# Gate products of a group issued behind the turning of the probabilities instead of in front of it

## The chip, the cores and the metric

One Trainium2 chip, all 8 cores. Each core computes one of the eight sequences of the batch (2048 rows of 512 numbers); the weights are the same for all. The metric is the device time in microseconds (us) of the slowest core. TensorE is PE in the profile, VectorE is DVE, ScalarE is ACT, GpSimd is POOL, SyncE (which issues nearly all transfers here) is SP.

## The reference

A block with two residual steps, `x = x + attention(layernorm(x))` and `x = x + ffn(layernorm(x))`. The attention mixes two kinds per head (16 heads of 32):

```python
local  = window attention over the last 128 rows            # softmax(q k^T) v, per head
remote = attention of each row over 64 pooled chunks, projected with rout_w + rout_b
gate   = sigmoid(local @ gl_w + remote_h @ gr_w)             # one number for each row and head
mixed  = gate * local + (1.0 - gate) * remote_h
out    = mixed @ out_w + out_b
```

The feed-forward step is one 512 x 512 product with a weight rounded to 4 bits plus a product of rank 16. The change concerns the products under `gate`.

## The kernel before

The 2048 rows are worked on in 8 groups of 256 rows (two tiles of 128). A loop body runs for the groups -1 to 6, and a separate order written out by hand (`last`) for group 7 and what remains. In a body each engine runs through 8 steps; a step stands for one tile and one chunk of 4 heads (128 channels) of the window attention. Every engine has its own program in that order, and semaphores join them. On TensorE a step is:

- `scores(g, s)`: the products of q and k of this step, into the banks `ps_prev` and `ps_own` (L556, L559, L564);
- the work of `between[s]`: the large products of this group and of its neighbours, into four banks used in a fixed ring (`wide`): q and k of the next group (`qk`, L542), values, the remote part, the gates, the projection and the feed-forward product;
- `turn` of the step two back: four transposes of the normalised probabilities into `ps_pt` (L573);
- `attend` of the step three back: 8 products (16 records) of the turned probabilities with the values into `ps_loc` (L588).

A product with all 128 columns of the array appears in the trace as `128*128`, one that uses the array as four parts of 32 columns as `128*32`. `attend` and `gates` are of the second kind; `qk`, `turn`, `scores` and the others of step 3 use all columns (scores `96*128`).

At step 3 of the bodies 1 to 6, `gates(g, 0)` and `gates(g, 1)` compute the sums under the sigmoid for the two tiles of group g-1: 4 products with `gate_l` on the local part and 4 with `gate_r` on the remote part for a tile (L744); fp32 products have two records each, so the trace lists 8 and 8. They wait for `loc_out` (ScalarE has copied `ps_loc` to `loc`, L975), for `rem_out` (the remote part, L967) and for their bank of the ring. `gates` does nothing in body 0.

What follows the gates: ScalarE at step 3 takes the exponentials of step 2 (`exps`, L893), then `gates` (a tanh L985 and a scaled copy L987 for each tile), then copies `qk(g, 2)` out (L921), then at step 4 takes the scores (`take_prev`, L884), the 16 instructions of the remote attention's exponentials (L948), and the exponentials of step 3. VectorE makes the low half of the gates (`gate_parts`, L1565) at the end of step 3, and inverts the sums of the exponentials (`invert`, L1465), masks the turned probabilities (`part`, L1472 and L1473, semaphore `pt_out`), merges the scores (`combine`, L1456 and L1460) in each step. At step 5 it also does `finish(g, 0)` (L1633), which completes a stored tile. TensorE spreads the gates over the channels (`gate_rows`, L754) in step 4.

SyncE issues in this order in each body: the transposes of x (L458), the load of x (L430), the residual (L451), the transposes of y, twelve copies to `q_st` (L475), the store of the tile that `finish(g, 0)` made (L493), twelve copies to `k_st` (L475), the second store. `scores` of step 0 of the next group waits until all of `q_st` and `k_st` have landed. `turn` waits for `norm_done` (GpSimd has normalised that step, L1217) and for `pt_out` of the step before. `attend` of step 0 waits for `pt_out` and for the same `loc_out` as the gates of the second tile.

Of the kernel before, what the change touches and what calls it, by code (L numbers as in the profile page):

```python
# [88 lines left out]
def preln_block(nc, x, qkv_w, qkv_b, rq_w, rq_b, rkv_w, rkv_b, rout_w, rout_b, out_w, out_b, gl_w, gr_w,  # L89
# [11 lines left out]
    with ExitStack() as ctx:  # L101
# [212 lines left out]
        def after(eng, s, n):  # L314

            if n > 0:
                eng.wait_ge(s, n)

        def is_group(g):
            return 0 <= g < NG  # L320

        def steps_of(g, p, s, back):

            n = s - back
            return (g, p, n) if n >= 0 else (g - 1, 1 - p, n + STEPS)
# [11 lines left out]
        def ring_bank(g, kind, n=0):  # L337

            return wide[ring_at[kind, n, g + OFFSET[kind]] % BANKS]

        def ring_free(pe, g, kind, n=0):

            at = ring_at[kind, n, g + OFFSET[kind]] - BANKS
            if at >= 0:
                before, m, group = ring_uses[at]
                since = NG - Y_BY_PE if before == "yt" else 0
                pe.wait_ge(RING_OUT[before], PER_GROUP[before] * (group - since) + m + 1)
# [4 lines left out]
        def ring_done(mm, kind):  # L352
            mm.then_inc(RING_MM[kind], 1)
# [158 lines left out]
        def _(pe):  # L512
# [13 lines left out]
            def turn_tops(n):  # L526

                pe.wait_ge(amax_done, n + 1)
                pe.transpose(ps_pt[:, 0:P], amax[:], ident[:]).then_inc(tops_turned, 1)
# [8 lines left out]
            def three(outp, lhs, rhs, n):  # L538

                terms = [(k, a, b) for k in range(n) for a, b in ((0, 0), (0, 1), (1, 0))]  # L540
                for t, (k, a, b) in enumerate(terms):
                    mm = pe.matmul(outp, lhs(a, k), rhs(b, k), start=(t == 0), stop=(t == len(terms) - 1))  # L542
                return mm
# [56 lines left out]
            def turn_x(g, j):  # L600

                if g + 1 < X_BY_PE:
                    after(pe, xlo, GT_TILES * (g + 1) + j + 1)
                    ring_free(pe, g, "xt", j)
                    turn_rows(g, xs, "xt", j)

            def pool_rows(g):

                if is_group(g + 1):
                    after(pe, xlo, GT_TILES * (g + 2))  # L610
                    ring_free(pe, g, "pool")
                    for j in range(GT_TILES):
                        for k in range(KC):
                            for part in range(2):
                                mm = pe.matmul(ring_bank(g, "pool")[:, k * GC + j * TC:k * GC + j * TC + TC],
                                               xs[:, j, part, k * P:k * P + P], pool16[:],
                                               start=(part == 0), stop=(part == 1))
                    ring_done(mm, "pool")

            def qk(g, n):  # L620

                q = 1 - g % 2
                if is_group(g + 1):
                    if g == -1:
                        pe.wait_ge(low_done["qk", n], 1)
                    if g + 1 < X_BY_PE:
                        after(pe, xtr_out, GT_TILES * (g + 2))
                    else:
                        for j in range(GT_TILES):
                            after(pe, x_turned[j], 16 * (g + 2 - X_BY_PE))  # L630
                    ring_free(pe, g, "qk", n)
                    dst = ring_bank(g, "qk", n)
                    for u in range(2):
                        f = (2 * n + u) * P
                        mm = three(dst[:, u * GTOK:u * GTOK + GTOK], lambda s, k: wqk[:, s, k, f:f + P],
                                   lambda s, k: xT[:, q, s, k, :], KC)
                    ring_done(mm, "qk")
# [12 lines left out]
            def values(g, j):  # L650

                p = g % 2
                if is_group(g):
                    if g == 0:
                        pe.wait_ge(low_done["v", 0], 1)
                    ring_free(pe, g, "v", j)
                    mm = three(ring_bank(g, "v", j)[:], lambda s, k: xT[:, p, s, k, j * P:j * P + P],
                               lambda s, k: wv[:, s, k, :], KC)
                    ring_done(mm, "v")

            def latent_scores(g):

                if is_group(g):
                    after(pe, rq_out, g + 1)
                    after(pe, rk_out, g + 1)
                    ring_free(pe, g, "ls")
                    for j in range(GT_TILES):
                        mm = pe.matmul(ring_bank(g, "ls")[:, j * LH * LAT:(j + 1) * LH * LAT], rqT[:, j * P:j * P + P],  # L668
                                       rk_bd[:].rearrange("p h l -> p (h l)"), start=True, stop=True)
                    ring_done(mm, "ls")  # L670
# [53 lines left out]
            def latent_v_turn(g):  # L724

                if is_group(g):
                    after(pe, rk_out, g + 1)
                    ring_free(pe, g, "vt")
                    ring_done(pe.transpose(ring_bank(g, "vt")[:, 0:P], rvT[:].rearrange("p t l -> p (t l)"), ident[:]),
                              "vt")  # L730

            def gates(g, j):

                q = 1 - g % 2
                if is_group(g - 1):
                    if g == 1:
                        pe.wait_ge(gate_w_done, 1)
                    after(pe, loc_out, GT_TILES * (g - 1) + j + 1)
                    after(pe, rem_out, 2 * g)
                    ring_free(pe, g, "gate", j)  # L740
                    t = slice(j * P, j * P + P)
                    for side, w in enumerate((gate_l, gate_r)):
                        for n in range(NC):
                            mm = pe.matmul(ring_bank(g, "gate", j)[HD * n:HD * n + HD, 0:P], w[:],  # L744
                                           rem[:, n, t] if side else loc[:, q, n, t], start=(side == 0), stop=(side == 1))
                    ring_done(mm, "gate")
# [46 lines left out]
            def body(g, p):  # L793


                between = [
                    lambda: (turn_x(g, 0), turn_x(g, 1), pool_rows(g), values(g, 0)),
                    lambda: (latent_scores(g), latent_v_turn(g), qk(g, 0), latent_kv(g)),
                    lambda: (remote(g, 0), remote(g, 1), qk(g, 1)),
                    lambda: (qk(g, 2), gates(g, 0), gates(g, 1)),  # L800
                    lambda: (qk(g, 3), gate_rows(g, 0), gate_rows(g, 1)),
                    lambda: (values(g, 1), ffn(g, 0), latent_turn(g)),
                    lambda: (rq(g), ffn(g, 1), latent_out(g)),
                    lambda: (project(g, 0), project(g, 1)),
                ]
                if g == -1:
                    pe.wait_ge(ident_done, 2)
                    pe.wait_ge(dve_consts, 1)
                    turn_x(g, 0), turn_x(g, 1), pool_rows(g)
                    turn_tops(0), spread_tops(0)  # L810
                    qk(g, 0), qk(g, 1), qk(g, 2)
                    turn_tops(1), spread_tops(1)
                    qk(g, 3)
                    turn_a()
                    a_times_b(0), a_times_b(1)

                    pe.wait_ge(ab_copied, 1)
                    a_times_b(2), a_times_b(3)
                    latent_kv(g), rq(g)
                    return  # L820
                if g == 0:

                    pe.wait_ge(consts, CONSTS)
                    pe.wait_ge(ab_copied, KC)

                    between[0](), between[1]()
                    turn_tops(2)
                for s in range(STEPS):
                    scores(g, p, s)
                    if (g, s) == (0, 0):  # L830
                        spread_tops(2)
                    if g or s > 1:
                        between[s]()
                    for act_on, back in ((turn, 2), (attend, 3)):
                        at = steps_of(g, p, s, back)
                        if is_group(at[0]):
                            act_on(*at)

            def last(g):
# [15 lines left out]
                turn_y(g + 2, 1), ffn(g + 2, 0), ffn(g + 2, 1)  # L855

            run(body, last)

        @block.scalar
# [876 lines left out]
```

## Time and profile before

| | |
|---|---|
| median of 3 runs | 454.37 us (452.94 to 454.77) |
| the profiled execution | span of the slowest core (5) 454.4 us; the other cores 444.8 to 452.8 us |
| TensorE busy | 401.3 us, 88% |
| VectorE busy | 388.6 us, 86% |
| ScalarE busy | 320.3 us, 70% |
| GpSimd busy | 291.7 us, 64% |

For the profiled execution the profile gives the span from the first to the last instruction, 454.4 us, which lies within 0.1 us of the median; no separate device time of it is listed. The engines' shares are means over stages: the start-up with its weights up to about 110 us, the bodies 1 to 6, and the hand-ordered end from about 378 us. A TensorE record's end is modelled, since products overlap, so differences between starts are used below.

### The profile page before, as it was taken

How to read it: one execution, taken by the hardware profiler on the slowest of the kernel's cores; microseconds unless marked ns; L12 is line 12 of the kernel's file. 1: busy time of each engine (PE TensorE's matmuls, PEld its weight loads, DVE VectorE, ACT ScalarE, POOL GpSimd, SP SyncE). 2: the span in 40 equal slices, each digit the busy share in tenths (PEclk: the TensorE clock that was granted, in tenths of full speed). 3: DMA queues.
4: the chain of work that ended last, by engine and by line, in shares of the span. 5: the costliest groups of instructions: out<-in, count | busy, mean ns of one | idle time of the engine just before them, and what ended most of it. 6: DMA issues, size and time to landing. Idle time of an engine off the chain costs nothing.

```text
span 454.4 us, 11726 instructions; the slowest of 8 cores (444.8 to 454.4 us)
## 1 busy us (share of the span) xinstructions
PE 401.3 (88%) x4234; PEld 275.5 (61%) x4234; DVE 388.6 (86%) x834; ACT 320.3 (70%) x992; POOL 291.7 (64%) x282
## 2 busy tenths in 40 slices
PE   0384989688988999999999999999999999899785
PEld 0273578357855886578647865786578655645432
DVE  4788959989999999899989998999998869979652
ACT  1454749988996698569856986589748965997411
POOL 3983204654877777577756785668756755846872
PEclk9997688969999999999999999999999999989799
DMA  6978401353025321872246123622343232000201
GB/s 175 289 75 269 111 2 28 78 71 107 13 60 126 108 50 46 150 130 43 53 122 154 40 60 84 175 48 71 83 128 48 71 94 71 2 2 1 92 25 69
DMA packets 45897, 38.95 MB, mean 86 GB/s; under 512 B 29888, under 2 KB 30912, under 8 KB 45840
## 3 DMA queue, kind: packets, MB, share of 16 engines
q1 hardware_dynamic: 43872, 38.03, 34.3%
q8 instruction: 34, 0.56, 0.6%
q0 software_dynamic: 416, 0.17, 0.3%
q14 instruction: 23, 0.19, 0.2%
q10 hardware_dynamic: 1552, 0.01, 0.2%
HBM read 15.64 MB, written 4.19 MB: 44 GB/s over the span
## 4 chain that ended last, share of the span: by engine, by line
PE 71%; ACT 12%; DVE 9%; issue 4%; DMA 3%; POOL 0%; SPq 0%; DVEq 0%; ACTq 0%
PE wide L542 45%; PE ps_loc L588 6%; PE ps_pt L573 6%; ACT prob L893 4%; PE ps_prev L556 3%; DMA stage<-L_attn_qkv_w 3%; PE ps_own L564 2%; PE wide L744 2%; PE wide L668 1%; DVE prob_t L1473 1%; ACT lat_s L948 1%; ACT prob L884 1%; DVE prob L1456 1%; PE wide L691 1%; ACT qk_f L921 1%
## 5 line engine op out<-in xcount | busy, mean ns | idle before, releaser
L893 ACT ACTIVATE prob<-prob,ebias,scales 128x128 f32<-128x128 f32 x256 | 123.3, 483 | 2.1
L1217 POOL TENSOR_TENSOR prob<-prob,pinv 128x512 f32<-128x512 f32 x64 | 66.7, 1042 | 81.6 <-DVE pinv L1465 81.6
L542 PE MATMUL wide<-xT,wqk 128*128 128x256 f16 x768 | 94.7, 283 | 4.3 <-DVE wqk L397 4.1
L542 PEld LDWEIGHTS wide<-xT,wqk 128*128 128x128 f16 x768 | 77.3, 102 | 16.0 <-DVE wqk L397 4.1
L884 ACT ACTIVATE prob<-ps_prev 128x512 f32<-128x512 f32 x60 | 35.3, 588 | 47.7 <-PE ps_prev L559 47.7
L1149 POOL TENSOR_TENSOR qk_s<-qk_f,qk_s 128x512 f16<-128x512 f32 x32 | 38.2, 1194 | 31.8 <-DVE qk_s L1547 31.7
L1456 DVE COPY_PREDICATED prob<-own_mask,ps_own 128x512 f32<-128x512 int32 x64 | 46.8, 731 | 6.5 <-ACT prob L884 4.6
L1472 DVE TENSOR_TENSOR prob_t<-ps_pt,prev_t 128x512 f32<-128x512 f32 x64 | 43.0, 671 | 7.7 <-PE ps_pt L573 7.7
L893 ACT ACTIVATION_READ_ACCUMULATOR prob<-prob,ebias,scales 128x1 f32 x256 | 47.9, 187 | 0.0
L542 PE MATMUL wide<-wffn,yT 128*128 128x512 f16 x192 | 47.6, 402 | 0.0
L1460 DVE TENSOR_REDUCE negm<-prob 128x4 f32<-128x512 f32 x64 | 43.9, 686 | 2.2
L542 PE MATMUL wide<-wv,xT 128*128 128x512 f16 x192 | 44.1, 379 | 0.0
L588 PE MATMUL ps_loc<-prob_t,vals 128*32 128x128 f32 x1024 | 41.8, 283 | 2.1 <-DVE prob_t L1473 2.1
L921 ACT ACTIVATE qk_f<-wide,qkv_bias,scales 128x256 f32<-128x256 f32 x64 | 32.2, 551 | 16.3 <-PE wide L542 16.3
L1473 DVE TENSOR_TENSOR prob_t<-ps_pt,own_t 128x512 f32<-128x512 f32 x64 | 43.5, 680 | 0.0
L542 PE MATMUL wide<-wout,mT 128*128 128x512 f16 x192 | 42.9, 379 | 0.0
L573 PE MATMUL ps_pt<-ident,prob 128*128 128x128 f32 x256 | 40.9, 284 | 2.3 <-DVE prob_t L1473 1.7
L573 PEld LDWEIGHTS ps_pt<-ident,prob 128*128 128x128 f32 x256 | 30.0, 145 | 11.0 <-issue 4.5
L542 PEld LDWEIGHTS wide<-wffn,yT 128*128 128x128 f16 x192 | 19.4, 102 | 23.7 <-issue 5.1
L588 PEld LDWEIGHTS ps_loc<-prob_t,vals 128*32 128x32 f32 x1024 | 24.7, 110 | 13.3 <-issue 10.4
L542 PEld LDWEIGHTS wide<-wout,mT 128*128 128x128 f16 x192 | 18.4, 98 | 20.8
L542 PEld LDWEIGHTS wide<-wv,xT 128*128 128x128 f16 x192 | 17.8, 97 | 19.1 <-issue 0.2
(238 smaller groups left out, 849.4 us busy)
## 6 DMA issues: line engine op xcount, KB each, us to landing
q_st<-qk_s SPq DMA_DIRECT2D x96, 64.0 KB, 2.0
k_st<-qk_s SPq DMA_DIRECT2D x96, 64.0 KB, 2.0
xin<-L_attn_x SPq DMA_DIRECT2D x8, 512.0 KB, 4.7
stage<-L_attn_x SPq DMA_DIRECT2D x8, 512.0 KB, 4.7
y<-stage SPq DMA_DIRECT2D x16, 256.0 KB, 2.1
stage<-L_attn_qkv_w SPq DMA_DIRECT2D x4, 512.0 KB, 10.3
vals<-L_attn_qkv_w SPq DMA_DIRECT2D x1, 1024.0 KB, 17.3
prob_t<-L_attn_rkv_w SPq DMA_DIRECT2D x1, 512.0 KB, 13.2
```

Of the source, the lines that this page charges most:

```text
L542: mm = pe.matmul(outp, lhs(a, k), rhs(b, k), start=(t == 0), stop=(t == len(terms) - 1))
L573: mm = pe.transpose(ps_pt[:, h * P:h * P + P], prob[:, slot(g, s), h, :], ident[:])
L588: mm = pe.matmul(ps_loc[HD * h:HD * h + HD, c * P:c * P + P], vals[:, p, j + side, f:f + HD], prob_t[:, s % 2, side, h, :], start=(side == ...
L884: act.activation(dst, ps_prev[:], ACT.Copy).then_inc(prev_out, 1)
L893: ins = act.activation(prob[:, slot(g, s), h, :], prob[:, slot(g, s), h, :], ACT.Exp, scale=s_exp, bias=ebias[:, s % 2, h:h + 1], accum_ou ...
L921: ins = act.activation(qk_f[:, n % 2, u, :], ring_bank(g, "qk", n)[:, u * GTOK:u * GTOK + GTOK], ACT.Identity, bias=qk_bias[:, f:f + 1], s ...
L1149: pool.tensor_tensor(qk_s[:, 1, 2 * n:2 * n + 2, :], qk_f[:, n % 2], qk_s[:, 0, 2 * n:2 * n + 2, :], ALU.subtract).then_inc(qk_lo, 1)
L1217: pool.tensor_tensor(prob[:, slot(g, s)], prob[:, slot(g, s)], pinv[:, s % 2].unsqueeze(2).to_broadcast([P, HQ, P]), ALU.mult).then_inc(no ...
L1456: dve.copy_predicated(prob[:, slot(g, s)], own_mask[:].unsqueeze(1).to_broadcast([P, HQ, P]).bitcast(I32), ps_own[:].rearrange("p (h k) -> ...
L1460: dve.tensor_reduce(negm[:, s % 2], prob[:, slot(g, s)], AX_X, ALU.max, negate=True).then_inc(max_done, 1)
L1472: dve.tensor_tensor(prob_t[:, s % 2, 0], src, prev_t[:].unsqueeze(1).to_broadcast([P, HQ, P]), ALU.mult)
L1473: dve.tensor_tensor(prob_t[:, s % 2, 1], src, own_t[:].unsqueeze(1).to_broadcast([P, HQ, P]), ALU.mult).then_inc(pt_out, 1)
```

## The change

At step 3 of the bodies the two calls of `gates` leave `between[3]`, where they ran ahead of `turn` and `attend`, and are issued after `turn` and directly ahead of `attend`. The order on TensorE at step 3 was scores, `qk(g, 2)`, gates, turn, attend, and becomes scores, `qk(g, 2)`, turn, gates, attend. The order of the other engines, the ring of banks, the transfers and the hand-ordered end stay as they are.

```diff
                     lambda: (remote(g, 0), remote(g, 1), qk(g, 1)),
-                    lambda: (qk(g, 2), gates(g, 0), gates(g, 1)),
+                    lambda: qk(g, 2),
                     lambda: (qk(g, 3), gate_rows(g, 0), gate_rows(g, 1)),
@@
                     for act_on, back in ((turn, 2), (attend, 3)):
                         at = steps_of(g, p, s, back)
+                        if (s, back) == (3, 3):
+                            gates(g, 0), gates(g, 1)
                         if is_group(at[0]):
                             act_on(*at)
```

## Rows read from the trace of the kernel before

**Rows 1.** The page's part 1, TensorE: busy us, share, instructions

```profile
PE 401.3 (88%) x4234; PEld 275.5 (61%) x4234; DVE 388.6 (86%) x834; ACT 320.3 (70%) x992; POOL 291.7 (64%) x282
```

**Rows 2.** Busy time by stretch: length, PE, PEld, DVE, ACT, POOL, clock, DMA, GB/s

```profile
160.00:180.00 20.00, 20.00 (x245) 14.70 (x243) 18.53 (x39) 18.74 (x67) 15.80 (x14) 1.00 0.24 55
380.00:400.00 20.00, 17.61 (x201) 11.70 (x200) 19.20 (x37) 15.64 (x51) 14.89 (x14) 0.97 0.05 19
```

**Rows 3.** Spans and granted clocks of the cores

```profile
core 0: 452.8 us, clock 0.962
...
core 5: 454.4 us, clock 0.958
```

**Rows 4.** TensorE's timeline, group 2 step 3: start, length, engine, line, operation, count

```profile
161.91 2.79 PE L542 MATMUL wide<-xT,wqk 128*128 128x256 f16 x24
164.63 0.42 PE L744 MATMUL wide<-loc,gate_l 128*32 128x128 f32 x8
...
165.31 0.40 PE L744 MATMUL wide<-stage,gate_r 128*32 128x128 f32 x8
165.64 0.66 PE L573 MATMUL ps_pt<-ident,prob 128*128 128x128 f32 x4
166.22 0.65 PE L588 MATMUL ps_loc<-prob_t,vals 128*32 128x128 f32 x16
```

**Rows 5.** TensorE's timeline, group 2 step 2

```profile
157.70 2.78 PE L542 MATMUL wide<-xT,wqk 128*128 128x256 f16 x24
160.32 0.60 PE L573 MATMUL ps_pt<-ident,prob 128*128 128x128 f32 x4
160.85 0.64 PE L588 MATMUL ps_loc<-prob_t,vals 128*32 128x128 f32 x16
```

**Rows 6.** TensorE's timeline, group 7 in the hand-ordered end

```profile
392.71 0.42 PE L744 MATMUL wide<-loc,gate_l 128*32 128x128 f32 x8
...
393.61 0.62 PE L588 MATMUL ps_loc<-prob_t,vals 128*32 128x128 f32 x16
```

**Rows 7.** ScalarE's timeline, group 2 step 3

```profile
165.42 0.35 ACT L985 ACTIVATE gate<-wide,scales 128x128 f32<-128x128 f32 x1
```

**Rows 8.** The timeline of group 1, TensorE, ScalarE and VectorE; idle time in brackets

```profile
120.42 0.43 PE L744 MATMUL wide<-loc,gate_l 128*32 128x128 f32 x8
...
121.13 0.37 ACT L985 ACTIVATE gate<-wide,scales 128x128 f32<-128x128 f32 x1 [0.24 <-PE wide L744]
...
128.93 0.18 DVE L1465 RECIPROCAL pinv<-psums 128x4 f32<-128x4 f32 x1 [0.85 <-ACT prob L893]
...
137.53 0.63 PE L573 MATMUL ps_pt<-ident,prob 128*128 128x128 f32 x4 [1.32 <-DVE prob_t L1473]
```

**Rows 9.** VectorE's timeline, group 2 step 4

```profile
173.20 0.18 DVE L1465 RECIPROCAL pinv<-psums 128x4 f32<-128x4 f32 x1 [1.01 <-ACT prob L893]
```

**Rows 10.** SyncE's issues in groups 2 and 4: start, length of all issues

```profile
181.15 0.37 SPq L493 DMA_DIRECT2D y<-stage  x1
181.56 7.33 SPq L475 DMA_DIRECT2D k_st<-qk_s  x12
...
274.75 9.38 SPq L475 DMA_DIRECT2D k_st<-qk_s  x12
```

**Rows 11.** The copies to k_st over the whole run, from issue to landing

```profile
DMA to landing us min/median/max: 1.9/2.0/3.8
```

**Rows 12.** TensorE's timeline, scores of step 0 of groups 3, 4 and 5

```profile
191.67 0.40 PE L556 MATMUL ps_prev<-k_st,q_st 96*128 96x128 f16 x4
...
238.65 0.38 PE L556 MATMUL ps_prev<-k_st,q_st 96*128 96x128 f16 x4 [0.68 <-issue]
...
285.69 0.38 PE L556 MATMUL ps_prev<-k_st,q_st 96*128 96x128 f16 x4 [0.76 <-issue]
```

**Rows 13.** GpSimd's timeline, normalising of step 1 of group 2

```profile
162.11 1.04 POOL L1217 TENSOR_TENSOR prob<-prob,pinv 128x512 f32<-128x512 f32 x1
```

**Rows 14.** TensorE's timeline, gates of group 4

```profile
257.82 0.43 PE L744 MATMUL wide<-loc,gate_l 128*32 128x128 f32 x8
```

## The prediction

> **What bounds the kernel now.** I read the page first: TensorE is busy 88% of the span, VectorE 86% [rows 1]. These are means over different stages, so the second view is the busy time by stretch. In the bodies TensorE is full (20.00 of 20 us, clock 1.00), in the hand-ordered end it is not (17.61) [rows 2]. The reader is to see there that at step 3, the place of the change, the kernel is bound by TensorE's own sequence: a microsecond taken out of it counts, a wait elsewhere counts only when it comes back to TensorE. Third, the timelines of TensorE, to find the spacing of its pieces [rows 4, 5, 6]. Fourth, the waits and the timelines of the other engines, to find what a later gate delays [rows 7, 8, 9, 10] and where that returns to TensorE [rows 8, 12]. The chain of waits tells the same: it lies almost wholly on TensorE in the bodies, with the exception of group 1, where it goes through the gates, ScalarE and VectorE. Group 1 has no feed-forward products yet, so TensorE waits for others there.
>
> **What stays the same.** No instruction is added or removed, no transfer moved, no ring bank used in another order. The gates sit in no queue but TensorE's and pass only `turn` of step 1. They still stand ahead of `attend`, which waits for the same copy of `ps_loc` anyway. The change applies in bodies 1 to 6, six times.
>
> **Term 1, TensorE's sequence gets shorter.** From the start of `qk(g, 2)` to the start of `attend` before: 166.22 - 161.91 = 4.31 us [rows 4]. Its pieces are not additive, as starts show a cost wherever the array goes between 128 columns and four parts of 32. A run of 24 such products up to a following turn takes 160.32 - 157.70 = 2.62 us [rows 5], up to the gates 164.63 - 161.91 = 2.72 us [rows 4]: 0.10 us more. From the last quarter of the gates to the turn it is 165.64 - 165.31 = 0.33 us [rows 4]; when instead `attend` follows, which has the same four parts, the whole gates take 393.61 - 392.71 = 0.90 us [rows 6], against 165.64 - 164.63 = 1.01 us [rows 4]: 0.11 us more. The turn itself up to a following piece with parts takes 160.85 - 160.32 = 0.53 us behind `qk` [rows 5] and 166.22 - 165.64 = 0.58 us behind the gates [rows 4]. The new order qk, turn, gates, attend is made of measured pieces: 2.62 + 0.53 + 0.90 = 4.05 us. The gain is 4.31 - 4.05 = 0.26 us for a group in which TensorE sets the pace. Two of the four changes of layout go away, since gates and `attend` now follow each other.
>
> The Trainium skill, page "TensorEngine Tiling (Array Packing)", section Tiling Modes, says that changing the tiling mode (not the tile alone) drains TensorE. The trace agrees that such a change costs, 0.10 and 0.11 us in rows 4 to 6. By "TensorE: Matmul & The Clock Gate", Part 2, the drain is about 128 cycles; as an estimate from these two pages two changes at 2.4 GHz are worth 0.11 us for a group instead of 0.26, and the sum below would be about -0.1 us instead of -0.9. I go by the rows, which contain the weight loads that are held up as well.
>
> **Term 2, the gates finish later.** Their start after the start of `qk(g, 2)` moves from 2.72 us [rows 4] to 2.62 + 0.53 = 3.15 us [rows 5]: 0.43 us later. Who waits for it is ScalarE, and behind its tanh stand `qk(g, 2)`'s copy, the next scores, the 8 exponentials of the remote attention and the exponentials of step 3. In group 1 ScalarE was already waiting (0.24 us for the gates), and started the tanh 121.13 - 120.42 = 0.71 us after the gates' start [rows 8]. In group 2 it did so after 165.42 - 164.63 = 0.79 us without an idle bracket [rows 4, 7], so it has 0.08 us of slack and slips 0.35 us. VectorE waits for the exponentials of step 3 (1.01 us in group 2, 0.85 us in group 1) [rows 8, 9], so the slip reaches VectorE too.
>
> Group 1: VectorE then works without a gap until TensorE's turn at 137.53, which waits 1.32 us for it [rows 8]. The whole 0.43 us arrives there, and the time saved ahead of it is lost in the wait: **+0.43 us**. That is the second term of the sum.
>
> Groups 2 to 5: nothing on TensorE waits for VectorE until the next group, where step 0's scores need `k_st`. These copies stand on SyncE behind the store that `finish(g, 0)` of VectorE releases: 181.56 - 164.63 = 16.93 us after the gates' start in group 2, and 274.75 - 257.82 = 16.93 us in group 4 [rows 4, 10, 14]. Such a fixed distance shows a chain of work without slack, from gates to copies. It slips 0.35 us, while TensorE comes 0.26 us earlier: the margin shrinks by 0.61 us. How wide is it? In group 2 the twelve issues take 7.33 us (0.61 each) [rows 10], so the last starts at 188.28; landing takes 2.0 us [rows 11], 190.28. TensorE reached step 0 at 191.67 without waiting [rows 12], so the margin is 1.39 us and 0.78 us remain. The cover holds, but less of it. In group 4 on core 5 the twelve issues took 9.38 us [rows 10]: 284.13 - 0.78 + 2.0 = 285.35, and TensorE waited 0.76 us until 285.69 [rows 12]. Before group 4 it waited 0.68 us [rows 12]; the longest landing of the run is 3.8 us, 1.8 over the median [rows 11], which is enough for that. These two waits would each grow by up to 0.61 us if the same slow transfers recur.
>
> Group 6: its next group belongs to the hand-ordered end, and in it nothing is stored from new loads; I count only the 0.26 us.
>
> **What is not paid.** Turn moves ahead by 1.01 + 0.10 = 1.11 us, and so needs `norm_done` sooner. GpSimd ends normalising at 162.11 + 1.04 = 163.15 [rows 13]; TensorE is ready at 161.91 + 2.62 = 164.53, so 1.4 us cover it. If GpSimd were later than that, TensorE would stand still with the gates ready behind the turn. VectorE gets the turned probabilities earlier, but does not wait for them at step 3, so there is no gain.
>
> **The sum.** Five groups at -0.26 and group 1 at +0.43: -0.87 us. On a core with core 5's two late transfers 2 x 0.61 = +1.22 us come on top: +0.35 us. The bounds of the first term are 0.10 us a group (only the one change of layout in front of the gates) and 0.31 us (2 x 0.10 plus 0.11), thus -0.1 and -1.1 us. The bounds of group 1 are 0 (its wait absorbs nothing but VectorE catches up) and +0.43. The device time is the slowest core's; core 0 ended at 452.8 us and core 5 at 454.4 [rows 3], so even if core 5 loses its late transfers (-1.44) the slowest stays near 452.5. Between -0.87 and +0.35 I take -0.4 us, as late transfers are common to the slowest core. Against the profiled execution (span 454.4 us, the median of the runs 454.37) this gives **454.0 us**.
>
> **Rivals.**
>
> 1. *The gain without the loss.* If ScalarE or VectorE recovers the 0.43 us in group 1, the six groups give 6 x 0.26 = 1.56 us: 452.8 us. Against it: the exponentials and VectorE's work up to 137.53 show no gap but the one that waits for ScalarE [rows 8].
> 2. *The copies to `k_st` become the bound, slower.* The place is step 0 of groups 3 to 6; the price is what the last landing exceeds the remaining 0.78 us of margin by. If all four groups have issues like core 5's 9.38 us, the wait is 0.76 + 0.61 = 1.37 us in each. Against the 1.44 us waited before, the result is -0.87 + 4 x 1.37 - 1.44 = +3.2 us: 457.6 us. It decides once the issues and the landing of the copies together take more than 0.78 us longer than group 2's. For it: the trace has such groups. Against it: two of four on one core only.
> 3. *The turn waits for GpSimd.* With normalising 1.04 us late in each group [rows 13] the 1.4 us cover it; only past that does TensorE stand. Its time is practically that of the forecast, 454 us; in group 1 alone some tenths could be added.
> 4. *The change does nothing visible:* the cost of a layout change only moves to another border. Then the first term is 0 and group 1 stays: 454.4 + 0.43 = 454.8 us.
>
> **How the numbers follow.** A measurement of this kernel tells about 0.5%, 2.3 us, from no change; its three runs before lay 1.8 us apart. Forecast 0.66, rival 1 0.12, rival 2 0.09, rival 3 0.05, rival 4 0.08. The forecast's own range, with the spread of the runs, is 452.8 to 455.4 us. For 8 in 10 over all cases I take 452.3 to 456.0: it holds the first rival and the fourth and leaves most of the second out above. Faster by over 0.5% is a part of rival 1 and the low edge of the forecast: 0.07. Slower by over 0.5% is rival 2 with the high edge: 0.09. The same: 0.84.
>
> **What the changed profile would show.** Step 3 of groups 2 to 6: `attend` starts 4.05 us after `qk(g, 2)`, not 4.31; the gates directly ahead of it take 0.90 us; no idle bracket on the turn. ScalarE's tanh now waits for the gates in every group, 0.3 to 0.4 us in groups 2 to 6. The distance from the start of `qk(g, 2)` to the first copy to `k_st` grows from 19.65 to 20.00 us. The turn of group 1's step 6 waits again for VectorE, longer. Groups follow each other 0.26 us faster where scores of step 0 don't wait; the number of brackets there says how much of the gain is given back. I am wrong if the turn waits for GpSimd, if the pieces do not add to 4.05 us, or if scores of step 0 wait by more than 1 us in most groups.

## The result, and the profile after

The changed kernel took 456.45 us, median of 9 runs (453.88 to 457.71), beside 454.37 us for nine runs of the kernel before (452.48 to 454.96). The ratio is 1.0051 with an interval of 1.0031 to 1.0071: slower by half a per cent, 2.1 us. The forecast was 454.0 with a range up to 456.0, which the time exceeds by 0.45 us. A later repeat of the changed kernel (e10 below) gave 1.0030 [1.0011, 1.0048]. So the sign is settled, and the size on the slowest core is 1.4 to 2.1 us. Ratios and means below leave out executions in which the cores of one die ran longer at a lower clock than the others; where that held for nearly all of them, as in e5 to e8, only the four cores of the other die are read.

The first view is the page's part 1 with the spans. Busy time of TensorE is almost what it was [rows 1]: the loss is no work, but waiting. Line numbers of the changed kernel behind the edit are higher by 2.

```profile
PE 401.7 (88%) x4234; PEld 276.1 (61%) x4234; DVE 388.1 (85%) x834; ACT 320.8 (70%) x992; POOL 291.6 (64%) x282
...
core 0: 454.1 us, clock 0.954
...
core 2: 456.0 us, clock 0.955
```

Next TensorE's timeline of group 2, steps 3 to 5, core 2, where [rows 4] stood before.

```profile
162.10 2.79 PE L542 MATMUL wide<-xT,wqk 128*128 128x256 f16 x24
164.72 0.60 PE L573 MATMUL ps_pt<-ident,prob 128*128 128x128 f32 x4
165.25 0.43 PE L744 MATMUL wide<-loc,gate_l 128*32 128x128 f32 x8
...
166.15 0.62 PE L588 MATMUL ps_loc<-prob_t,vals 128*32 128x128 f32 x16
...
171.85 2.75 PE L542 MATMUL wide<-wv,xT 128*128 128x512 f16 x12
174.78 0.59 PE L542 MATMUL wide<-wffn,yT 128*128 128x512 f16 x2 [0.17 <-ACT qk_f L923]
```

The forecast's pieces, 2.62 + 0.53 + 0.90, are there to the hundredth, and `attend` starts 166.15 - 162.10 = 4.05 us after `qk(g, 2)`. No bracket stands on the turn. But the last line has a bracket that no core of the kernel before shows in the bodies. `ffn(g, 0)` waits for ScalarE's copy `qk_f`. The bracket reads 0.17 us because ends of matmuls are modelled; from start to start it is 174.78 - 171.85 = 2.93 us. Before it was 174.54 - 171.95 = 2.59:

```profile
171.95 2.75 PE L542 MATMUL wide<-wv,xT 128*128 128x512 f16 x12
174.54 2.75 PE L542 MATMUL wide<-wffn,yT 128*128 128x512 f16 x12
```

So 0.34 us are lost here in a group that had just gained 0.26 (0.29 up to `values`: 10.04 to 9.75 us from `qk(g, 2)`). The copy itself, ScalarE after, same group; the gates' tanh ahead of it is the line that answers to [rows 7]:

```profile
165.96 0.37 ACT L987 ACTIVATE gate<-wide,scales 128x128 f32<-128x128 f32 x1 [0.25 <-PE wide L744]
...
173.63 1.00 ACT L923 ACTIVATE qk_f<-wide,qkv_bias,scales 128x256 f32<-128x256 f32 x2
```

The tanh starts 165.96 - 162.10 = 3.86 us after `qk(g, 2)`, against 3.51 [rows 4, 7]: the slip of 0.35 us that was forecast. The second line is the copy of `qk(g, 3)`, which frees the bank into which `ffn(g, 0)` writes, four places further in the ring (`qk(g, 3)`, two of `gate_rows`, `values(g, 1)`, then `ffn(g, 0)`). It starts 11.53 us after `qk(g, 2)`. Before, 11.16:

```profile
173.07 1.00 ACT L921 ACTIVATE qk_f<-wide,qkv_bias,scales 128x256 f32<-128x256 f32 x2
```

`ffn` may start 174.78 - 173.63 = 1.15 us behind the copy's start. Before that was 173.07 + 1.15 = 174.22, with TensorE ready at 174.54: 0.32 us of slack. The copy came 0.37 later and TensorE 0.29 earlier, 0.66 against 0.32, hence the 0.34. The distance of 1.15 us is the same (1.14 or 1.15) in all five groups of this kernel, and also in e11 below, where TensorE has its old order; in the kernel before it is 1.46 us. In no run does `ffn` start less than 1.13 us behind this copy, so it is this copy that holds it up. Groups now follow each other in 46.28 us from gates to gates, against 46.23: all of the gain and 0.05 more is gone.

Group 1, TensorE (this row beside the last one of [rows 8]):

```profile
117.45 2.78 PE L542 MATMUL wide<-xT,wqk 128*128 128x256 f16 x24 [0.24 <-DVE rvT L1530]
...
131.46 0.66 PE L680 MATMUL wide<-ident,lat_s 128*128 128x128 f32 x4 [1.51 <-POOL lat_s L1211]
...
137.71 0.63 PE L573 MATMUL ps_pt<-ident,prob 128*128 128x128 f32 x4 [1.32 <-DVE prob_t L1475]
```

and before, on core 5:

```profile
117.71 2.78 PE L542 MATMUL wide<-xT,wqk 128*128 128x256 f16 x24 [0.26 <-DVE rvT L1528]
...
131.28 0.66 PE L680 MATMUL wide<-ident,lat_s 128*128 128x128 f32 x4 [0.78 <-POOL lat_s L1209]
```

From `qk(1, 2)` to the turn it is 137.71 - 117.45 = 20.26 us, against 137.53 - 117.71 = 19.82: +0.44, forecast +0.43. But the time is lost earlier, at the product of `lat_s`, the turned scores of the remote attention: from `qk(1, 2)` to its start it was 13.57 us and is 14.01, the whole 0.44, and its bracket was 0.78 and is 1.51. It waits for GpSimd, which waits for VectorE, which waits for ScalarE's exponentials. The wait at the turn has kept its 1.32.

SyncE's issues after, core 2, as [rows 10]:

```profile
182.12 7.49 SPq L475 DMA_DIRECT2D k_st<-qk_s  x12
...
228.39 7.47 SPq L475 DMA_DIRECT2D k_st<-qk_s  x12
235.91 1.85 SPq L493 DMA_DIRECT2D y<-stage  x1
...
275.35 8.69 SPq L475 DMA_DIRECT2D k_st<-qk_s  x12
```

The first copy to `k_st` goes out 182.12 - 162.10 = 20.02 us after `qk(g, 2)`, as forecast (20.00). The waits of TensorE between 140 and 348 us, core 2:

```profile
PE ps_prev L556 <- issue: 1.0, 2, 0.6
PE wide L542 <- ACT qk_f L923: 0.7, 4, 0.2
```

The second line stands on all eight cores. The first stands on seven of eight after (0.2 to 1.4 us), and before on core 5 alone (1.4 us, the two brackets of [rows 12]). It is the step 0 scores of groups 4 to 6, as in [rows 12]. How it comes about shows in the issues of group 3 on core 0, before:

```profile
228.18 7.48 SPq L475 DMA_DIRECT2D k_st<-qk_s  x12
235.70 1.70 SPq L493 DMA_DIRECT2D y<-stage  x1
```

and after, the issues and the same copies as a group (ns of one, shortest, median, longest):

```profile
227.62 8.85 SPq L475 DMA_DIRECT2D k_st<-qk_s  x12
236.52 0.58 SPq L493 DMA_DIRECT2D y<-stage  x1
```

```profile
L475 SPq DMA_DIRECT2D k_st<-qk_s x12: 507/591/1968, 227.6 to 234.5; - x12
```

In both stretches one single issue is long, 1.70 and 1.97 us, where the others take 0.5 to 0.6. On this core it was the store behind the copies, which nobody waits for (on seven of eight cores before, that store took 1.14 to 1.70 us), and after it is one of the copies. In group 3 the twelve issues took 7.35 to 7.58 us on every core before; after, 8.0 to 8.9 on four of eight (four in e10, two in e12). A second kind comes with short issues and one late landing: core 2 after in group 3, 7.47 us of issues, landing up to 3.5 us and a wait of 0.6; core 5 before, 7.53, 3.8 and 0.7 [rows 11, 12].

From which length TensorE waits can be read on both kernels as the issues less the group's excess: before, core 5, group 4, 9.38 - (47.05 - 46.23) = 8.56 us; after, core 4, 8.69 - (46.72 - 46.28) = 8.25. The margin shrank by 0.31 us, not by 0.61, since TensorE comes later by what it waits at `ffn`. Group 4's issues take 7.9 to 9.4 us before (8.35 on the mean core) and 8.4 to 9.1 after (8.73), right at the edge. The lower edge alone, with the issues of before, would take the mean wait of group 4 from 0.11 to 0.24 us; the longer issues take it to 0.48. The first step follows from the slip, the second is seen and not explained.

### The profile page after: what moved, and what is told of

It is laid out like the page before. It is cut to its first block, busy times and chain, and to the rows that moved or that the text cites. A ratio compares the mean times of both kernels' runs of the same rounds, so it can differ in the third digit from the quotient of the medians.

```text
span 456.0 us, 11726 instructions; the slowest of 8 cores (444.9 to 456.0 us)
## 1 busy us (share of the span) xinstructions
PE 401.7 (88%) x4234; PEld 276.1 (61%) x4234; DVE 388.1 (85%) x834; ACT 320.8 (70%) x992; POOL 291.6 (64%) x282
## 4 chain that ended last, share of the span: by engine, by line
PE 58%; ACT 16%; DVE 14%; issue 6%; DMA 3%; POOL 1%; SPq 1%; DVEq 0%; ACTq 0%
PE wide L542 38%; ACT prob L895 5%; PE ps_loc L588 5%; PE ps_pt L573 5%; DMA stage<-L_attn_qkv_w 3%; PE ps_prev L556 2%; DVE prob L1458 2%; DVE prob_t L1475 2%; ACT qk_f L923 2%; ACT lat_s L950 2%; PE ps_own L564 2%; DVE qk_s L1549 1%; ACT prob L886 1%; PE wide L668 1%; DVE prob_t L1474 1%
## 5 line engine op out<-in xcount | busy, mean ns | idle before, releaser
L542 PE MATMUL wide<-wffn,yT 128*128 128x512 f16 x192 | 48.7, 409 | 1.0 <-ACT qk_f L923 0.9
```

## The experiments

Two theories were set against each other. **Theory 1:** TensorE's shorter sequence is real, and the loss is ScalarE's slip (at `ffn(g, 0)`'s bank, in group 1, and at `k_st`). **Theory 2** stands for the rivals: the new order itself costs TensorE something, by layout changes or through the clock in the hand-ordered end, or the difference is only the spread of chips and transfers. In all runs `groups` is the distance from gates to gates at full clock, and the kernel before was run beside them.

**e1_after_copy_first.** The changed kernel, ScalarE's copy ahead of its gates:

```diff
-                        lambda: (gates(g, 0), gates(g, 1), qk(g, 2)),
+                        lambda: (qk(g, 2), gates(g, 0), gates(g, 1)),
```

> The changed kernel with one edit on ScalarE: at step 3 it copies qk(g, 2) out before it takes the two gates, not after. ScalarE then has 0.9 us of ready work at the place where it waited for the later gates. Theory 1 (the loss is ScalarE's slip of 0.35 us, which reaches TensorE through the ring bank of ffn(g, 0), the turn of group 1 and the copies to k_st): no idle bracket before the tanh in groups 2 to 6, ffn(g, 0) starts 2.59 us after values(g, 1) and not 2.93, groups 45.97 us apart and not 46.28, group 1 to 2 back to 44.2 us or less, time 1 to 3 us below the changed kernel's 456.4. Theory 2 (the loss comes from somewhere else, as the clock in the end or transfers that happen to be slow): the groups may come closer but the time stays at 456 +- 1 us.

Ratio 0.9984 [0.9959, 1.001]. Groups 45.95 us (46.28 less 0.33), group 1 43.87 against 44.65, `values` to `ffn` 2.59 to 2.60, no wait for `qk_f` on any core. Group 2 on core 1:

```profile
158.90 2.79 PE L542 MATMUL wide<-xT,wqk 128*128 128x256 f16 x24
...
168.65 2.75 PE L542 MATMUL wide<-wv,xT 128*128 128x512 f16 x12
171.25 2.75 PE L542 MATMUL wide<-wffn,yT 128*128 128x512 f16 x12
...
170.07 1.00 ACT L923 ACTIVATE qk_f<-wide,qkv_bias,scales 128x256 f32<-128x256 f32 x2
```

The copy of `qk(g, 3)` starts 11.17 us after `qk(g, 2)`, as in the kernel before, and `ffn` 1.18 us behind it: 0.03 us of slack are left. Single waits of 0.2 to 0.4 us at step 0 remain on four cores. The copy of `qk(g, 2)` now lies in the time in which ScalarE would wait for the gates.

**e2_before_copy_first.** The same edit on the kernel before.

> The kernel before with the same edit on ScalarE alone (control). ScalarE hardly waited for the gates there (0.24 us, in group 1 only), so theory 1 expects groups at 46.23 us as before, at most 0.2 us gained in group 1, and a ratio of 1.000 +- 0.002. If the edit by itself made the kernel faster by 1 us or more, the first experiment would say nothing on the place of the gates.

1.0009 [0.9987, 1.0032]. Groups stay 46.23, group 1 goes to 43.87. ScalarE's order alone gives nothing in a group in which TensorE sets the pace, and 0.35 us in group 1, where at most 0.2 was expected. Together with e1: TensorE's own gain is 46.23 - 45.95 = 0.28 us a group, and it is real when nothing stops it. That speaks against a cost of the new order inside the bodies.

**e3_after_kst_first.** The changed kernel, SyncE's copies ahead of both stores:

```diff
-                load_residual(g), turn_y(g, 0), turn_y(g, 1), stack_q(g), store(g, 0), stack_k(g), store(g, 1)
+                load_residual(g), turn_y(g, 0), turn_y(g, 1), stack_q(g), stack_k(g), store(g, 0), store(g, 1)
```

> The changed kernel with one edit on SyncE: the twelve copies to k_st are issued ahead of the store of finish(g, 0), so they wait for the split of qk(g, 3) (about 1.7 us earlier) and no longer for that store. Theory 1 has part of the loss in the smaller margin of these copies: scores of step 0 then never wait, every group is 46.28 us from the next (the wait of ffn(g, 0) stays), and the slowest core's time falls by the 1 to 1.6 us that the profiled cores 0 and 2 waited there. Against it: if those waits are not on the chain, the time stays at 456.4.

1.001 [0.9975, 1.0045], which doesn't show the 1 to 1.6 us expected. The trace tells more, on core 4, SyncE and TensorE:

```profile
176.74 7.49 SPq L475 DMA_DIRECT2D k_st<-qk_s  x12
...
168.55 2.75 PE L542 MATMUL wide<-wv,xT 128*128 128x512 f16 x12
171.48 2.75 PE L542 MATMUL wide<-wffn,yT 128*128 128x512 f16 x12 [0.17 <-ACT qk_f L923]
```

The copies go out 2.1 us earlier (14.79 us behind the gates, not 16.87). The waits of step 0 are gone on all cores, those of `ffn` remain with 2.93 us, and groups are 46.28 us throughout at full clock. The two losses are separate.

**e4_before_scalar_delay.** The kernel before, with one added copy of 128 columns on ScalarE ahead of the gates, whose result nothing uses:

```diff
+            def delay(g):
+                if is_group(g - 1):
+                    act.activation(diag[:], f_bias[:, 0:P], ACT.Copy)
...
-                        lambda: (gates(g, 0), gates(g, 1), qk(g, 2)),
+                        lambda: (delay(g), gates(g, 0), gates(g, 1), qk(g, 2)),
```

> The kernel before, gates where they were, with one additional ScalarE copy of 128 columns ahead of the gates at step 3 (about 0.31 us, its result is not used). It gives the slip of ScalarE without the gain of TensorE. Theory 1: the slack of ffn(g, 0) before was about 0.3 us, so ffn waits 0 to 0.1 us in groups 2 to 6, group 1 grows by about 0.3 us, and the margin of the copies to k_st shrinks by 0.3 us, so that scores of step 0 wait on more cores than core 5: +0.5 to +2 us. Theory 2 (the order of TensorE itself costs): no change.

1.003 [0.999, 1.0071]. The delay was 0.21 us, under the slack of 0.32: no wait at `ffn`, groups 46.23, and group 1 44.22, not +0.3 as expected: ScalarE waited 0.24 us for the gates there [rows 8], more than the delay. Step 0 waited on one core (0.7 us, two waits). Too small to be a test; e11 makes the delay longer.

**e5_before_again, e6_after_again, e7_both, e8_before_kst_first.** The two kernels again, the changed one with both edits (e1's and e3's), and the kernel before with e3's. Only cores 4 to 7 are read.

> The unchanged kernel once more, to have its groups profiled on the chip of the experiments and its spread over many runs. Both theories: ratio 1.000 +- 0.003, groups 46.23 us apart where the clock is full and scores of step 0 don't wait, ffn(g, 0) 2.59 us after values(g, 1), group 1 44.2 us.

> The changed kernel once more beside the unchanged one on the same chip. Theory 1 (ScalarE's slip): group 1 44.65 us, groups 46.28 us, plus waits of step 0's scores wherever the twelve copies to k_st take over 8.2 us to issue; ratio 1.002 to 1.005 to the kernel before. Theory 2 (much of the 0.5% was the chip's spread in the first measurement): ratio within 1.000 +- 0.002.

> The changed kernel with both edits: ScalarE copies qk(g, 2) out ahead of the gates, and SyncE issues the copies to k_st ahead of the store of finish(g, 0). Theory 1: no wait of ffn(g, 0) and none of step 0's scores, group 1 43.85 us, every other group 45.95 us, the bodies from group 1's gates to group 6's 227.7 us where the clock is full, against 229.15 before without any wait: -1.5 us, and -2 to -3 us against cores that waited. Ratio 0.993 to 0.997. Theory 2: ratio 1.000.

> The kernel before with SyncE's edit alone (control of the third and the combined run): the copies to k_st ahead of the store. Before, cores waited at step 0 seldom (core 5 twice). Theory 1: groups of 46.23 us without exception at full clock, ratio 0.998 to 1.000.

Mean span of cores 4 to 7 over the runs: before 449.18 (0.28 either way) and, again, 449.80 (0.26); changed 452.11 (0.43); both edits 448.08 (0.45); before with the copies first 449.51 (0.26). The bodies from group 1's gates to group 6's were 229.15, 230.07 to 230.59, 227.66 and 229.15 us, leaving out four cores whose group 1 took 1.4 to 2.0 us longer at a lower clock (0.76 to 0.86 somewhere between 130 and 142 us). The order of SyncE alone is worth nothing to the kernel before, whose margin sufficed on these cores. On this chip the changed kernel loses 2.3 to 2.9 us on the mean of the four cores, and its bodies only 0.9 to 1.4; in its profile all four have a lower clock in the hand-ordered end, and none in e5's.

**e9_both_again and e10_after_third**: the kernel with both edits and the changed kernel once more, on one chip beside the kernel before, for their ratios.

> The changed kernel with both edits (ScalarE copies qk(g, 2) out ahead of the gates, SyncE issues k_st ahead of the store) once more, since the chip of the last measurement had a slow die. Theory 1 (ScalarE's slip makes the loss): below the kernel before, ratio 0.994 to 0.998; bodies 227.7 us from group 1's gates to group 6's on cores at full clock. Theory 2 (the place of the gates costs by itself, as through the clock in the hand-ordered end): above 1.000.

> The changed kernel on the same chip as the others of this call. Theory 1: ratio 1.003 to 1.007 as at first; bodies 229.8 us plus the waits of step 0's scores, 0.3 to 1.6 us. In the hand-ordered end the stretch from group 7's gates to the next group's first gates, 27.98 us at full clock, was 29.1 us on 4 of 8 cores of the changed kernel and on 1 of 8 of the kernel before, where the granted clock had fallen. If that belongs to the change, 3 or more of 8 cores show it again.

e10: 1.0030 [1.0011, 1.0048], bodies 229.86 to 231.91 us. The lower clock in the hand-ordered end was on three of eight cores, as the criterion stated above asked; more on it below. Its waits on core 4, from 140 to 348 us:

```profile
PE ps_prev L556 <- issue: 1.5, 3, 0.7
PE wide L542 <- ACT qk_f L923: 0.7, 4, 0.2
```

e9: 0.9987 [0.9968, 1.0006], where 0.994 to 0.998 was expected; bodies 227.65 us on seven of eight cores, no wait of TensorE in that stretch on any core. TensorE, ScalarE and SyncE in group 2 of core 0:

```profile
157.88 2.79 PE L542 MATMUL wide<-xT,wqk 128*128 128x256 f16 x24
...
161.93 0.62 PE L588 MATMUL ps_loc<-prob_t,vals 128*32 128x128 f32 x16
...
167.63 2.75 PE L542 MATMUL wide<-wv,xT 128*128 128x512 f16 x12
170.22 2.75 PE L542 MATMUL wide<-wffn,yT 128*128 128x512 f16 x12
...
161.39 1.00 ACT L923 ACTIVATE qk_f<-wide,qkv_bias,scales 128x256 f32<-128x256 f32 x2
162.29 0.35 ACT L987 ACTIVATE gate<-wide,scales 128x128 f32<-128x128 f32 x1
...
175.43 7.47 SPq L475 DMA_DIRECT2D k_st<-qk_s  x12
```

TensorE has the changed order (161.93 - 157.88 = 4.05), `ffn` comes 2.59 us behind `values`, and the copies have 2.5 us more room. The two kernels differ only in ScalarE's and SyncE's order and their intervals don't overlap: what the changed kernel loses to this one lies in the engines behind TensorE.

The ratio is that of the slowest of eight cores. The mean over all eight cores, of the executions that the ratios compare (one standard error in brackets):

| kernel | mean over the cores, us | beside the kernel before, us |
|---|---|---|
| before | 449.76 (0.17) | |
| changed (e10) | 450.59 (0.20) | +0.8 (0.3) |
| changed with both edits (e9) | 448.18 (0.19) | -1.6 (0.3) |
| before with the longer delay (e11) | 451.00 (0.21) | +1.2 (0.3) |
| change from group 2 (e12) | 450.51 (0.25) | +0.8 (0.3) |

So the 1.5 us that the bodies gain with both edits are there on the mean core.

**e11_before_longer_delay.** e4 with two such copies, TensorE's order untouched: the loss without the change.

```diff
+            def delay(g):
+                if is_group(g - 1):
+                    act.activation(diag[:], f_bias[:, 0:P], ACT.Copy)
+                    act.activation(amax[:], f_bias[:, 0:P], ACT.Copy)
```

> The kernel before with two additional ScalarE copies (about 0.62 us) ahead of the gates at step 3. One copy moved the copies to k_st by 0.21 us and made neither ffn(g, 0) nor group 1 wait. Theory 1 puts the slack of ffn(g, 0) at 0.27 us and that of group 1 at 0.24 us: with two copies the slip is 0.5 us, ffn(g, 0) waits 0.2 to 0.3 us, so it starts 2.8 to 2.9 us after values(g, 1), groups are 46.4 to 46.5 us apart, group 1 takes 44.6 us. The time rises by 1.5 to 3 us with TensorE's order untouched. If ffn(g, 0) does not wait, the ring bank is not the cause.

Ratio 1.0056 [1.0028, 1.0084]: as slow as the change, and on the mean core +1.2 us beside the change's +0.8. On core 0, ScalarE with the two copies, TensorE's `ffn` and the scores of group 4, SyncE in group 3:

```profile
165.35 0.29 ACT L991 ACTIVATE diag<-f_bias 128x128 f32<-128x128 f32 x1
165.55 0.29 ACT L992 ACTIVATE amax<-f_bias 128x128 f32<-128x128 f32 x1
165.75 0.35 ACT L985 ACTIVATE gate<-wide,scales 128x128 f32<-128x128 f32 x1
...
171.87 2.75 PE L542 MATMUL wide<-wv,xT 128*128 128x512 f16 x12
174.53 0.81 PE L542 MATMUL wide<-wffn,yT 128*128 128x512 f16 x3
...
238.44 0.38 PE L556 MATMUL ps_prev<-k_st,q_st 96*128 96x128 f16 x4 [0.41 <-issue]
...
228.17 8.71 SPq L475 DMA_DIRECT2D k_st<-qk_s  x12
```

The gates slip 0.40 us (165.75 - 165.35). `ffn` comes 2.66 us behind `values` instead of 2.59: 0.40 against 0.32 of slack is 0.08, less than the 0.2 to 0.3 expected, since here TensorE isn't early as well. Group 1 is 44.25, not the 44.6 expected: its tanh starts 0.78 us behind the gates, against 0.71 [rows 8], as the wait for the gates absorbs most of the copies. What it has in full is the lost margin at `k_st`, with long issues and waits of up to 0.9 us. Its bodies took 230.77 us on the mean core, 1.4 more than before, as with the change. So a ScalarE slip of 0.4 us alone reproduces the slowness, though through less of `ffn` and more of step 0.

**e12_change_from_group_2.** The change for groups 2 to 6 only.

```diff
+                    lambda: (qk(g, 2),) if g > 1 else (qk(g, 2), gates(g, 0), gates(g, 1)),
...
+                        if (s, back) == (3, 3) and g > 1:
```

> The change in groups 2 to 6 only; group 1 keeps the gates in front of the turn. Theory 1: group 1 back to 44.2 us, the later groups as in the changed kernel (46.28 us, ffn(g, 0) 2.93 us after values(g, 1)), and 0.43 us less than the changed kernel, which the time can hardly show: ratio to before 1.002 to 1.006.

1.0018 [0.9997, 1.004]. Group 1 has its old pace: from `qk(1, 2)` to `qk(2, 2)` 44.22 us, 44.65 in the changed kernel. The other groups are as in the changed kernel (46.28 us, 2.93 at `ffn`, up to three waits at step 0). The ratio lies between the kernel before and e10, as it should if group 1 is worth 0.43 us of 1.4, but its interval reaches both, so the time tells nothing of group 1; the trace does.

## Why the prediction was wrong, point by point

- **Term 1, TensorE's sequence: right.** 4.05 us measured, 4.05 forecast, in each of its three pieces; e1 and e9 give 0.28 us a group when nothing stops TensorE. The Trainium skill says in "TensorEngine Tiling (Array Packing)", section Tiling Modes, that a change of mode drains TensorE. These runs agree that such changes cost time, and put the removal of two at 0.26 to 0.28 us. The estimate of 0.11 us for two, from the 128 cycles of a drain in the Trainium skill's "TensorE: Matmul & The Clock Gate", Part 2, is too low here; the measurement decides.
- **Term 2, ScalarE slips by 0.35: right**, 0.35 in the trace; its wait for the gates shows as 0.25 us, under the 0.3 to 0.4 that was named. **Group 1 at +0.43: right** in size (44.65 against 44.22 us gates to gates), with the place wrong: it is lost at `lat_s`, not at the turn. The prediction called VectorE's work up to the turn free of gaps, but TensorE already waited 0.78 us at `lat_s` for it.
- **The step that failed** is "Groups 2 to 5: nothing on TensorE waits for VectorE until the next group", and the conclusion that only `k_st` could bring ScalarE's slip back. It looked for VectorE and overlooked ScalarE itself: its copy of `qk(g, 3)` frees `ffn(g, 0)`'s bank, with 0.32 us of slack in the trace of before. 0.66 us were taken from that. Four groups at -0.26 became four at +0.05, and group 6, also forecast at -0.26, came to about zero: from its gates to those of group 7 it took 41.81 us before and 41.34 after, of which 0.43 is only that its gates now stand later. A term of -1.3 us measured +0.2.
- **The margin at `k_st`: right in kind, wrong in two sizes that worked against each other.** It shrank by 0.31 us, not 0.61. On the other side the forecast took core 5's two late transfers as the rare case. Issues near 8.5 us in group 4 are the common case on all cores (five of eight above 8.0 before, eight after), and in group 3 the long issue fell on the copies on half the cores. Mean waiting at step 0 went from 0.22 us a core to 0.82. Rival 2 was this wait with a price of +3.2; it came to +0.6 on the mean core.
- **The turn and GpSimd: right**, no bracket. Rival 1 falls, as there was no gain, and so does rival 4, as TensorE's new order is cheaper by the forecast 0.26 us.

What the bodies lose divides as follows: group 1 +0.43, four groups +0.20, step 0 +0.60, together +1.23 us. Core 0's group 1 took 46.19 instead of 44.65 us with a granted clock of 0.83 from 130 to 140 us, one eighth of which is +0.19. That makes +1.42 us, and the bodies on the mean core went from 229.37 to 230.79, +1.42. In e10 they are +1.46. These are profiles of one execution each; over ten executions of e10 the mean core lost 0.8 us (0.3) and the slowest core 1.4. That the bodies' 1.4 equals the slowest core's 1.4 is therefore no proof, and the first measurement's 2.1 us holds up to 0.7 us more, which stays open. A part may lie in the hand-ordered end, where the granted clock fell on some cores. After, core 0 (length, busy time of PE, PEld, DVE, ACT and POOL, clock, DMA share, GB/s):

```profile
392.00:396.00 4.00, 3.56 (x79) 2.90 (x77) 3.86 (x10) 3.90 (x15) 2.66 (x3) 1.00 0.01 4
396.00:400.00 4.00, 2.63 (x17) 1.14 (x15) 4.00 (x8) 3.97 (x12) 2.49 (x3) 0.80 0.01 2
400.00:404.00 4.00, 4.00 (x35) 2.09 (x34) 1.98 (x4) 3.13 (x17) 1.67 (x2) 0.77 0.00 0
```

TensorE was busy 2.63 of 4 us when its clock fell towards the lower of its levels, 1.2 GHz, and the stretch between the gates of that end took about 29.1 us, not 27.98. In the profiled runs with TensorE's new order this was on 23 of 64 cores, with the old on 5 of 48. The counts go from none to six of eight between runs of the same order, and three of the old order's five are in e11, where only ScalarE is delayed. So whether it belongs to the change is not settled, nor is why the slowest core of the both-edits kernel gained only 0.6 us (0.9987, with 1.5 us at the interval's edge) when its mean core gained 1.6. Its TensorE order is the new one too, with the lower clock on four cores of eight in e9.

Nor is it settled what makes a single issue long, why it moved from the store onto the copies, and why group 4's issues became longer. That it falls on the copies of group 3 when ScalarE slips 0.35 to 0.4 us, with either order of TensorE, is seen in the changed kernel, e10 and e11, and more rarely in e12 (two cores of eight). With e1's or with both edits the copies of group 3 take 7.3 to 7.5 us on all cores.

By the slowest core no version that was run is faster than the kernel before beyond what the measurement can tell; on the mean core the one with both edits is.

## What to carry to other kernels

When work is moved later on the engine that sets the pace, list everything that this engine later takes from the engine behind, the ring's banks included: each start in the trace less the release that it needs is a slack, and the smallest of them decides, here 0.32 us. Subtract both what the follower slips and what the leader gains, since both eat the same slack. If a piece must come later, first put other ready work of the follower ahead of it: with one line of ScalarE's order (e1) the 0.33 us a group came back. And where a transfer lands close before its use, a margin is to be held against the spread of single issues on all cores, not against one group of one core. Where the time is that of the slowest of eight cores, look at the mean core as well: an effect of 1.6 us was clear there and not in the ratio.

## What the runs showed of the hardware

- A change from the 128-column layout to four parts of 32 cost 0.10 us and the way back 0.11 us, between starts [rows 4 to 6]; removing two of four gave 0.26 us at step 3 (4.31 to 4.05) and 0.28 us in the period of a group (e1).
- Of twelve like issues of 64 KB on SyncE one took 1.97 us where the median was 0.59. The long issue of group 3 was the store behind the copies on seven of eight cores before, and one of the copies on four of eight after.
- A bracket of 0.17 us on a matmul stood for a delay of 0.34 us between starts, so waits of TensorE are read from starts.
